# Attention: transposing the probabilities in pairs of blocks and in halves of 64 rows

**Profile.** How to read it: one execution, slowest core, us unless ns; L and a number is a source line. 1 busy time by engine, 2 the same in 40 slices (tenths; PEclk the granted TensorE clock), 3 DMA queues, 4 the chain that set the end, 5 groups by cost and what they waited for, 6 DMA issues and landing times. The chain is left out here.

```text
span 2087.2 us, 35385 instructions
## 1 busy us (share of the span) xinstructions
PE 1815.7 (87%) x11580; PEld 1498.9 (72%) x11580; DVE 1598.0 (77%) x4173; ACT 1336.5 (64%) x3106; POOL 705.7 (34%) x666
## 2 busy tenths in 40 slices
PE   8999999999999999998387587999899998942772
PEld 6888888888888888887277444888688877722662
DVE  6999999999999999996675575777577766668424
ACT  6888888888888888886355465666366643530323
POOL 0111111211111111111165612899279951000572
PEclk9999999999999999999588788999999999975886
DMA  7000000000000000003184300000000000040444
GB/s 236 1 1 1 1 1 1 1 1 1 1 1 1 1 1 1 1 1 73 29 127 131 89 13 1 1 1 1 1 1 1 1 1 5 2 124 27 106 88 94
DMA packets 64922, 61.41 MB, mean 29 GB/s; under 512 B 10699, under 2 KB 54709, under 8 KB 64613
## 3 DMA queue, kind: packets, MB, share of 16 engines
q1 hardware_dynamic: 52276, 41.50, 6.8%
q0 software_dynamic: 10384, 16.59, 5.0%
q10 hardware_dynamic: 2080, 1.05, 0.2%
HBM read 40.12 MB, written 18.73 MB: 28 GB/s over the span
## 5 line engine op out<-in xcount | busy, mean ns | idle before, releaser
L176 POOL TENSOR_TENSOR x<-x,scaled 128x512 f32<-128x512 f32 x128 | 167.2, 1306 | 802.9 <-DVE scaled L476 802.9
L461 DVE TENSOR_TENSOR probT<-turn_ps,probT 128x512 fp32r<-128x512 f32 x512 | 335.2, 686 | 63.2 <-ACT probT L359 63.1
L374 ACT ACTIVATE prob<-prob,negmax 128x512 f32<-128x512 f32 x512 | 375.4, 740 | 3.6 <-DVE negmax L455 3.6
L455 DVE CUSTOM_DVE_ANT_0 prob<-score_ps,bias 128x512 f32<-128x512 f32 x512 | 341.0, 684 | 6.7 <-issue 0.9
L359 ACT CAST probT<-turn_ps 128x512 fp32r<-128x512 f32 x512 | 283.7, 598 | 21.9 <-PE turn_ps L259 21.8
L259 PE MATMUL turn_ps<-ident,prob 128*128 128x128 f32 x2048 | 266.4, 273 | 1.3 <-DVE probT L461 1.1
L276 PE MATMUL work_ps<-probT,val 128*128 128x512 f32 x1024 | 257.3, 393 | 0.1
L259 PEld LDWEIGHTS turn_ps<-ident,prob 128*128 128x128 f32 x2048 | 236.9, 140 | 28.2 <-DVE probT L461 3.5
L276 PEld LDWEIGHTS work_ps<-probT,val 128*128 128x128 f32 x1024 | 187.5, 188 | 39.8 <-DVE probT L461 1.7
L247 PE MATMUL score_ps<-k,q 64*128 64x512 f32 x1536 | 213.6, 410 | 2.6 <-DVE negmax L455 2.3
L247 PEld LDWEIGHTS score_ps<-k,q 64*128 64x128 f32 x1536 | 135.0, 185 | 47.6 <-issue 19.7
(11 more groups left out here) (512 smaller groups left out, 4180.3 us busy)
## 6 DMA issues: line engine op xcount, KB each, us to landing
ew<-L_ffn_fc_weight SPq DMA_DIRECT2D x32, 256.0 KB, 3.2
bias<-bias_line SPq DMA_DIRECT2D x16, 448.0 KB, 7.7
mid_rows<-row SPq DMA_DIRECT2D x40, 128.5 KB, 4.0
last_rows<-row SPq DMA_DIRECT2D x40, 64.0 KB
rows_dram<-qk SPq DMA_DIRECT2D x1, 2304.0 KB, 18.9
x_rows<-x SPq DMA_DIRECT2D x4, 512.0 KB, 6.9
acc_dram<-zero POOLq DMA_DIRECT2D x1, 2048.0 KB, 16.3
out<-x SPq DMA_DIRECT2D x4, 512.0 KB
```

The costliest lines, as they stand in the source:

```text
L176: pool.tensor_tensor(mine, mine, scaled[a][:, :, :], ALU.add).then_inc(added, 1)
L374: act.activation(mine, mine, ACT.Exp, bias=negmax[p % 2][:, i, a:a + 1], scale=-1.0, accum_out=total[p % 4][:, i, a:a + 1]).then_inc(exp_d ...
L455: dve.tensor_tensor_reduce(prob[p % 2][a][:, i, :], score_ps[i % 2][a][:, :], bias[:, h, first:first + SEQ][:, ::-1], -1.0, 3.0e38, ALU.ad ...
L461: dve.tensor_tensor(probT[1][:, g % QT, :], turn_ps[g % 2][:, :], probT[0][:, g % QT, :].bitcast(F32), ALU.subtract).then_inc(turned_lo, 1)
```

**Timings so far.**

| what | value |
|---|---|
| the profiled execution, time | 2089.13 us |
| its span | 2087.2 us |
| from 200 to 1000 us of the span (attention nearly throughout): TensorE busy | 789.99 of 800 us, granted clock 0.99 |
| same stretch: VectorE busy | 711.25 us |
| same stretch: ScalarE busy | 659.44 us |
| VectorE idle before the rest of a turn (L461), same stretch | 52.9 us |
| one transposition (L259), mean | 273 ns |
| one score matmul (L247), median | 393 ns |
| weight load of a transposition (L259), median | 140 ns |
| one step, from the first weight load of a turn 0 to that of the next (501.26 to 515.97 us) | 14.71 us |

**Task.**

```python
q = (hidden_states @ Wq).reshape(B, S, N_HEADS, D_KV)
k = (hidden_states @ Wk).reshape(B, S, N_HEADS, D_KV)
v = (hidden_states @ Wv).reshape(B, S, N_HEADS, D_KV)
bias = compute_bias(rel_bias_table, S, S)
scores = jnp.einsum('bqhd,bkhd->bhqk', q, k) * (1.0 / math.sqrt(D_KV)) + bias
attn = jax.nn.softmax(scores, axis=-1)
ctx = jnp.einsum('bhqk,bkhd->bqhd', attn, v).reshape(B, S, N_HEADS * D_KV)
return ctx @ Wo
```

**Patch.** A turn now covers two key blocks, g and g+1, and runs for even g alone. Each 128x128 block becomes two transpositions, one of query rows 0 to 63 into bank 0 and one of rows 64 to 127 into bank 1, each with a 64x64 identity as the moving operand. Bank r thus holds row half r of both key blocks. ScalarE's copy and VectorE's subtraction of an index g take the bank g % 2 and write it into 64-element pieces of the two key blocks of probT. TensorE waits for both banks before such a turn and signals both when it ends; the context waits for both halves of a pair of key blocks. On TensorE, turn 1 moves from the head of a step into turn 0 at the end of the step before, and the transposition of the next rows of x comes ahead of turn 2.

```diff
--- before.py
+++ after.py
@@ -136,6 +136,12 @@
         tile_of = lambda i: slice(i * P, (i + 1) * P)
         wide = lambda w, p: w[:, p % PAIRS * P:(p % PAIRS + 1) * P]
         batch_of = lambda p: p // PAIRS
+        half_of = lambda r: slice(r * P // 2, (r + 1) * P // 2)
+        of_bank = lambda bank: bank[:, :].rearrange("p (c t q) -> p c t q", c=2, t=QT)
+
+        def turned(part, g):
+            first = g % QT // 2 * 2
+            return probT[part][:, first:first + 2, :].rearrange("p c (t r q) -> p c t r q", t=QT, r=2)[:, :, :, g % 2, :]
 
         @block.sync
         def _(sp):
@@ -249,15 +255,19 @@
                     mm.then_inc(score_done, 1)
 
             def turn(p, g):
+
                 if is_pair(p):
                     a, c = g // QT, g % QT
                     if c == 0:
                         pe.wait_ge(exp_done[a], QT * (p + 1))
-                    if p >= 1 or g >= 2:
-                        pe.wait_ge(turned_lo, 8 * p + g - 1)
-                    for t in range(QT):
-                        mm = pe.transpose(turn_ps[g % 2][:, tile_of(t)], prob[p % 2][a][:, t, tile_of(c)], ident[:, :])
-                    mm.then_inc(turn_done, 1)
+                    if p >= 1 or g:
+                        pe.wait_ge(turned_lo, 8 * p + g)
+                    for k in range(2):
+                        for t in range(QT):
+                            for r in range(2):
+                                mm = pe.transpose(of_bank(turn_ps[r])[:, k, t, :], prob[p % 2][a][half_of(r), t, tile_of(c + k)],
+                                                  ident[half_of(r), half_of(r)])
+                    mm.then_inc(turn_done, 2)
 
             def context(p, a):
 
@@ -271,7 +281,8 @@
                     if a == 0 and p % 2 == 0:
                         pe.wait_ge(val_lo, p + 2)
                     for c in range(QT):
-                        pe.wait_ge(turned_lo, 8 * p + QT * a + c + 1)
+                        g = QT * a + c
+                        pe.wait_ge(turned_lo, 8 * p + (g | 1) + 1)
                         for n in range(2):
                             mm = pe.matmul(work[a][:, :], val[p // 2 % 2][:, c, p % 2 * 2 + a, :], probT[n][:, c, :],
                                            start=(c == 0 and n == 0), stop=(c == QT - 1 and n == 1))
@@ -292,23 +303,19 @@
                     mm.then_inc(sum_done, 1)
 
             def step(s):
-                turn(s - 1, 1)
                 add_head(s - 2, 1)
                 queries(s + 1)
+                turn_next_rows(s)
                 turn(s - 1, 2)
-                turn(s - 1, 3)
-                turn_next_rows(s)
                 scores(s, 2)
                 scores(s, 3)
                 keys(s + 1)
                 context(s - 1, 0)
                 turn(s - 1, 4)
-                turn(s - 1, 5)
                 scores(s + 1, 0)
                 scores(s + 1, 1)
                 add_head(s - 1, 0)
                 turn(s - 1, 6)
-                turn(s - 1, 7)
                 values(s + 1)
                 context(s - 1, 1)
                 turn(s, 0)
@@ -356,7 +363,7 @@
                     act.wait_ge(turn_done, 8 * p + g + 1)
                     if g % QT == 0 and (g or p >= 1):
                         act.wait_ge(ctx_done, 2 * p + g // QT)
-                    act.copy(probT[0][:, g % QT, :], turn_ps[g % 2][:, :]).then_inc(turned_hi, 1)
+                    act.copy(turned(0, g), of_bank(turn_ps[g % 2])).then_inc(turned_hi, 1)
 
             def copy_context(p, a):
                 if is_pair(p):
@@ -458,8 +465,7 @@
             def rest_of_turn(p, g):
                 if is_pair(p):
                     dve.wait_ge(turned_hi, 8 * p + g + 1)
-                    dve.tensor_tensor(probT[1][:, g % QT, :], turn_ps[g % 2][:, :], probT[0][:, g % QT, :].bitcast(F32),
-                                      ALU.subtract).then_inc(turned_lo, 1)
+                    dve.tensor_tensor(turned(1, g), of_bank(turn_ps[g % 2]), turned(0, g).bitcast(F32), ALU.subtract).then_inc(turned_lo, 1)
 
             def invert(p):
                 if is_pair(p):
```

**Estimate beforehand.** TensorE, busy 789.99 of 800 us, was taken as the bound. Terms of -0.6 + 0.35 + 0.35 + 0.35, less some overlap, gave about +0.35 us a step, +22 us over 64 steps: 2111 us, range 2060 to 2155.

**Effect.** New time over old: 1.009, so slower.

The changed kernel takes 2109.33 us (median of 10 runs, 2104.57 to 2113.42), the kernel before 2090.53 us (10 runs, 2086.94 to 2095.36). The ratio is 1.009, with a 95% interval from 1.0077 to 1.0102: the change makes the kernel slower by 19 us. The profiled execution has a span of 2111.0 us, against 2087.2 before.

A forecast was written before the change was run, and what follows sets the result against it.

The forecast's parts named there:

- The cost of a block: Transpositions on TensorE: a pair of 64-column halves takes some 0.09 us a block, saving 0.02 for each of 32, 0.6 us a step.
- The switches: TensorE's changes between full and half arrays: about 0.1 us each, two more at two of four turns, 0.3 to 0.4 us.
- The wait of the last context: Third key block of the context needs turn 7's rest, ending 2.8 us after the start; TensorE, there after 2.55, stands about 0.35.
- The delay of the first copy: Both banks fill together, so the first copy starts near 0.92 us after the turn's start, not 0.64.
- The rival: A pair of halves takes only 0.06 us, blocks save 1.5 us a step, time near 2065 us, VectorE bounding; faster had 0.33.
- The wait of turn 2: Turn 2 on TensorE now waits for both rests of turns 0 and 1, adding another 0.3 to 0.4 us.
- an overlap of 0.1: In the sum for a step: some overlap of waits and switches, taken off the added time; the prediction gave no size.

**Why the prediction held.**

It forecast 2111 us, and slower with 0.60; measured were 2109.33 us and a ratio of 1.009. The sign and the size held, and the mechanism in the main: what the 64-row halves save is lost again in waits and in changes of array form, the switches of TensorE between matmuls on all 128 rows and on 64-row halves. But no term of the sum had its size, and one large wait wasn't in it. That the total came so close is luck in good part.

The main cause of the outcome is the pairing. A kernel that pairs the turns and leaves the blocks whole took 2180.61 us, 4.5% above before. The 64-row halves then win back about three quarters of that loss. The prediction named both sides, and the waits it named, of turn 2 and of the third key block of the second head's context, are the ones in the trace. With turns 6 and 7 alone put back, so that the wait of the last context goes and with it two changes of array form, the kernel took 2079.84 us and was faster than before. The waits alone would not have made the change a loss, though: a plain step saves 1.40 us by the halves, and loses 0.90 us in waits and 0.65 us in changes of form.

The sizes are read from the starts of TensorE's matmuls, as means over the plain steps between 150 and 960 us:

| from the start of ... to the start of what follows, us | before | whole blocks in pairs | after |
|---|---|---|---|
| queries, to turn 2 | 0.77 | 1.28 | 1.06 |
| turns 4 and 5, to the scores | 0.96 | 0.97 | 0.52 |
| the scores behind turn 4, to the output projection | 1.59 | 1.58 | 1.84 |
| output projection, to turn 6 | 1.00 | 1.08 | 1.09 |
| turns 6 and 7, to the values | 0.79 | 0.85 | 0.64 |
| last context, to turn 0 | 1.84 | 2.49 | 2.39 |
| turns 0 and 1, to the output projection | 0.87 | 0.87 | 0.75 |

**The cost of a block.** The prediction took 0.09 us for a block in two halves and called that its least certain term. It is 0.065 us: 16 half transpositions take 0.52 us to the next start. So the eight blocks of a pair save 0.35 us, and the four pairs 1.4 us a step, not 0.6. This is the most mis-sized term. Carrying over the 0.04 us that a pair of score matmuls costs above its 512 columns was the fault; at 64 columns that surplus is only 0.015 us.

**The switches.** They were put at 0.1 us each, 0.3 to 0.4 a step. From whole arrays to halves it is 0.09 to 0.11 us: 1.94 us from the first head's context to turn 4, where it was 1.83, and 1.93 us from the last context to turn 0 in the kernel with turns 6 and 7 alone put back, where it was 1.84. The way back is dearer: behind turns 0 and 1 TensorE reaches the output projection after 0.75 us, not 0.87, and behind turns 6 and 7 the values after 0.64 us, not 0.79, so that 0.12 and 0.15 us of the 0.35 saved are left. With some hundredths behind them, the two pairs that gained switches pay about 0.65 us a step, nearly all that they save (0.70). TensorEngine Tiling (Array Packing) in the Trainium skill, section Tiling Modes, Key Properties, says that a change of tiling mode drains the engine. The trace agrees in this: ahead of turn 4 the weight load stands 0.36 us for nothing that the profile shows, where before the change it ran 0.23 us ahead of its matmul.

**The wait of the last context.** Forecast were 0.35 us, as turn 7's rest would end 2.8 us after the start of turn 6 and TensorE would reach the third key block after 2.55; that difference is 0.25 us, not 0.35. In the trace TensorE could start on this block after 2.39 us (before: 2.51), the last rest ends after 2.67 us (before: 2.54), and the block's first matmul starts after 2.72 us, 0.33 us late. Behind such a wait the next turn also comes 0.12 us later than else (1.04 us from this matmul to a turn 0 in whole blocks, where it was 0.92). So the wait costs about 0.46 us. Its reason is the one given: the third key block, which needed turn 6's rest alone (1.95 us after the start), now needs turn 7's. The delay of the first copy is small, 0.76 us after the start instead of 0.64, and not 0.92. The rival said that at about 0.06 us a block the first copy would start no later than before and the kernel would end near 2065 us, bounded by VectorE. The blocks did come down to 0.065 us and the kernel still got slower, as the last rest, not the first copy, is what TensorE waits for.

**The wait of turn 2.** Forecast were 0.3 to 0.4 us. From the queries to turn 2 TensorE takes 0.29 us more than before, of which 0.10 us is the switch, so the wait costs 0.19 us. The weight loads stand 0.55 us there, but at a switch they stand 0.36 us without any wait. The forecast was too high; where the blocks stay whole and the rest of turn 1 comes later, it is 0.51 us.

**What the prediction didn't have.** First, the scores behind turn 4: TensorE reaches them earlier and stands for VectorE's maximum, 0.25 us a step (1.84 us, not 1.59). The prediction named VectorE as a bound only in its rival. Second, the rows of x, moved ahead of turn 2: the seven steps that transpose them lose 0.90 us each, 6 us in all, against 0.16 us for a plain step. With that transposition behind turn 2 again such a step lost 0.43 us, so the move itself is some 3 us. Third, the first and the last steps of the attention, some 5 us, whose cause was not looked into.

**The sum.** Saved are 1.40 us a plain step; lost are 0.65 in switches, 0.46 and 0.19 in the two waits named and 0.25 in the scores, 1.55 in all: +0.15, and +0.16 measured. The prediction had 0.6 saved and 1.05 lost, less an overlap of 0.1 that the trace doesn't have: +0.35 a step and +22 us. The plain steps so lose less than half of what was forecast, and the rows of x and the first and last steps, which it didn't have, fill up the 19 us. Gain and loss aren't independent in one place: of the 0.35 us that turn 4 saves, 0.25 come back at once as the scores' wait for VectorE.

**What to carry to other kernels.**

Look where the engine that sets the pace next waits for the results of the faster part; if a chain of other engines ends no earlier than the engine arrives, a saving ahead of it is lost, and a wait that moves ahead costs at once (here the third key block was reached 2.51 us after the start of turn 6, and the last rest ended after 2.54). A form that needs both buffers at once takes the double buffering away: price that by itself, as it can cost more (94 us here) than the form gains. Count the changes between whole and half arrays that each place adds: the two at turn 6 and the two at turn 0 each took nearly all of the 0.35 us that the pair had saved. Where the same form stands in several places, try it place by place: in turns 2 to 5 alone it made this kernel faster (2071.0 us), in the other four alone slower (2121.56 us).

**What the runs showed of the hardware.**

Two transpositions of 64 rows and 64 columns in fp32, into two banks, cost 65 ns together in a row of them, where one of 128 rows and 128 columns has a pitch of 108 ns. A single one lasts 223 ns, not 273: 50 ns less for 64 columns less. Their weight loads last as long as the full ones (medians of 138 and 140 ns), and 16 of them fit into 0.58 us; in the trace the two loads of a block start 3 ns apart, so those of the two row halves run side by side. TensorE: Matmul & The Clock Gate in the Trainium skill, section LDWEIGHTS (loading the stationary operand), has the load depend on the columns and not on the rows; the trace agrees, as both kinds load 128 columns, one on 64 rows and one on 128.

Changing from whole arrays to halves costs 0.09 to 0.11 us, read at turns 0, 4 and 6 and at the scores before the change. The way back costs more behind transpositions: of the 0.35 us that the halves of a pair save, 0.12 us are left at the output projection behind turn 0 (0.75 us, not 0.87) and 0.15 us at the values behind turn 6 (0.64 us, not 0.79), so 0.23 and 0.20 us are lost. No run isolated what makes it dearer.
